# Causal mask and row maximum of an attention kernel as one VectorE instruction per head and tile

### What is the reference?

```python
h = _layernorm(x) * (1 + ca) + sa
q, k, v = ...                       # rotary embedding on q and k
scores = jnp.einsum('bqhd,bkhd->bhqk', q, k) * scale
mask = jnp.tril(jnp.ones((seq_len, seq_len), dtype=bool))[None, None, :, :]
scores = jnp.where(mask, scores, NEG_INF)
weights = jax.nn.softmax(scores, axis=-1)
out = jnp.einsum('bhqk,bkhd->bqhd', weights, v)
...
x = x + ga * attention
h = _layernorm(x) * (1 + cb) + sb
x = x + gb * mixture(h)
```

### What was edited?

The addition of the mask and the reduction, each over both heads of a tile, become one instruction for each head, which computes (scores + mask) * -1 in place over the whole width of the tile and takes the minimum of it. The mask grows from 128 to 512 columns (zeros in front of the triangle). The exponential then has a scale of -1, and waits for its own head's instruction alone.

```diff
-        tri = sb(att, "tri", [P, P])
+        tri = sb(att, "tri", [P, S])
...
-                e.wait_ge(v_max, TB * n + idx + 1)
+                e.wait_ge(v_max, NU * n + unit + 1)
...
                 e.activation(prob[:, unit, 0:w], ps[:, bank_s(idx) + j, 0:w], ACT.Exp,
-                             bias=nmax[:, q.par, idx, j:j + 1],
+                             bias=nmax[:, q.par, idx, j:j + 1], scale=-1.0,
                              accum_out=den[:, q.par, 2 * i + j:2 * i + j + 1]).then_inc(a_exp, 1)
...
-            def dve_mask(e, q, idx):
+            def dve_peak(e, q, unit):
+                idx, j = unit // 2, unit % 2
                 w = (TILES[idx] + 1) * P
-                bank = bank_s(idx)
-                at = TB * q.n + idx + 1
-                e.wait_ge(p_s, at)
-                block_ = ps[:, bank:bank + 2, w - P:w]
-                e.tensor_tensor(block_, block_, tri[:].unsqueeze(1).to_broadcast([P, 2, P]),
-                                op=ALU.add).then_inc(v_tri, 1)
-
-            def dve_max(e, q, idx):
-                w = (TILES[idx] + 1) * P
-                bank = bank_s(idx)
-                e.wait_ge(v_tri, TB * q.n + idx + 1)
-                e.tensor_reduce(nmax[:, q.par, idx, :], ps[:, bank:bank + 2, 0:w], AX.X, ALU.max,
-                                negate=True).then_inc(v_max, 1)
+                e.wait_ge(p_s, TB * q.n + idx + 1)
+                block_ = ps[:, bank_s(idx) + j, 0:w]
+                e.tensor_tensor_reduce(block_, block_, tri[:, S - w:S], -1.0, HIGHEST, ALU.add, ALU.min,
+                                       nmax[:, q.par, idx, j:j + 1]).then_inc(v_max, 1)
...
                 if q1.live:
-                    dve_mask(e, q1, 0)
-                    dve_max(e, q1, 0)
-                    dve_mask(e, q1, 1)
-                    dve_max(e, q1, 1)
+                    dve_peak(e, q1, 0)
+                    dve_peak(e, q1, 1)
+                    dve_peak(e, q1, 2)
+                    dve_peak(e, q1, 3)
...
-        "tri": np.triu(np.full((P, P), MASKED, np.float32), 1),
+        "tri": np.concatenate([np.zeros((P, S - P), np.float32), np.triu(np.full((P, P), MASKED, np.float32), 1)], 1),
```

More of the change, by code:

```diff
@@ L46 @@
 MASKED = -1e30
+HIGHEST = 3e38
 TILES = (3, 0, 2, 1)
@@ L983, in adaln_kernel @@
             (p_qk, p_v, p_s, p_t, p_r, p_vp, p_out, a_exp, a_ev, a_hi, a_v, a_r, a_rep,
-             v_u, v_t, v_tk, v_tri, v_max, v_ev, v_rden, v_ot, g_qk, g_lo, g_wo, d_ur) = (
+             v_u, v_t, v_tk, v_max, v_ev, v_rden, v_ot, g_qk, g_lo, g_wo, d_ur) = (
                 sem("b_" + n) for n in (
                     "pqk", "pv", "ps", "pt", "pr", "pvp", "pout", "aexp", "aev", "ahi", "av", "ar", "arep",
-                    "vu", "vt", "vtk", "vtri", "vmax", "vev", "vrden", "vot", "gqk", "glo", "gwo",
+                    "vu", "vt", "vtk", "vmax", "vev", "vrden", "vot", "gqk", "glo", "gwo",
                     "dur"))
@@ L1319, in dve_slot @@
                 if q2.live:
-                    dve_mask(e, q2, 3)
-                    dve_max(e, q2, 3)
+                    dve_peak(e, q2, 6)
+                    dve_peak(e, q2, 7)
                 if q0.live:
@@ L1343, in dve_slot @@
                 if q1.live:
-                    dve_mask(e, q1, 2)
-                    dve_max(e, q1, 2)
+                    dve_peak(e, q1, 4)
+                    dve_peak(e, q1, 5)
                 if q2.live:
```

### What did one profiled run look like?

How to read it: one execution, slowest core, us unless ns; L and a number is a source line. 1 busy time by engine, 2 the same in 40 slices (tenths; PEclk the granted TensorE clock), 3 DMA queues, 4 the chain that set the end, 5 groups by cost and what they waited for, 6 DMA issues and landing times. The chain is left out here.

```text
span 996.9 us, 21240 instructions
## 1 busy us (share of the span) xinstructions
PE 907.6 (91%) x6278; PEld 659.0 (66%) x6278; DVE 830.6 (83%) x1816; ACT 740.4 (74%) x2070; POOL 570.1 (57%) x687
## 2 busy tenths in 40 slices
PE   5699999999999999999999999999999778999930
PEld 3466667676676677666766767677667556888820
DVE  6588888788988888888888888888998678899847
ACT  4487788878787887788778877787777654777725
POOL 1445456545666477657755675767466356765532
PEclk9799999999999999999999999999999989999975
DMA  8234443333344434433344434333443347899844
GB/s 250 81 93 105 111 109 95 94 93 104 94 109 113 117 99 124 115 93 94 108 118 107 110 112 118 96 100 111 110 108 96 110 162 274 290 317 321 311 136 131
DMA packets 124575, 135.53 MB, mean 136 GB/s; under 512 B 13837, under 2 KB 108571, under 8 KB 120496
## 3 DMA queue, kind: packets, MB, share of 16 engines
q1 hardware_dynamic: 118768, 122.42, 42.5%
q0 software_dynamic: 4544, 8.93, 2.7%
q10 hardware_dynamic: 1152, 2.85, 0.8%
HBM read 51.53 MB, written 39.49 MB: 91 GB/s over the span
## 5 line engine op out<-in xcount | busy, mean ns | idle before, releaser
L1364 POOL TENSOR_TENSOR four<-four 128x512 f32<-128x512 f32 x128 | 161.1, 1280 | 278.7 <-DVE ot L1306 178.2
L1171 ACT ACTIVATE prob<-ps,nmax 128x512 f32<-128x512 f32 (+3 forms) x512 | 264.4, 531 | 51.6 <-DVE nmax L1283 50.9
L1283 DVE TENSOR_REDUCE nmax<-ps 128x2 f32<-128x1024 f32 (+3 forms) x256 | 211.0, 824 | 8.8
L1090 PE MATMUL ps<-ident,prob 128*128 128x128 f32 x1280 | 192.4, 280 | 9.3 <-ACT probt L1192 4.9
L1090 PEld LDWEIGHTS ps<-ident,prob 128*128 128x128 f32 x1280 | 142.3, 141 | 60.3 <-ACT prob L1171 32.8
L1368 POOL TENSOR_TENSOR qk_lo<-four,qk_hi 128x512 fp32r<-128x512 f32 x128 | 163.4, 1300 | 1.5 <-ACT qk_hi L1199 1.5
L1276 DVE TENSOR_TENSOR ps<-ps,tri 128x256 f32<-128x256 f32 x256 | 109.4, 427 | 53.8 <-PE ps L1069 53.3
L1112 PE MATMUL ps<-probt,val 128*64 128x512 f32 (+3 forms) x1024 | 152.6, 440 | 0.0
L1192 ACT COPY probt<-ps 128x512 f32<-128x512 f32 (+2 forms) x256 | 125.2, 524 | 21.1 <-PE ps L1090 21.1
L1199 ACT CAST qk_hi<-four 128x512 fp32r<-128x512 f32 x128 | 79.4, 622 | 79.0 <-POOL four L1364 78.3
L1112 PEld LDWEIGHTS ps<-probt,val 128*64 128x64 f32 x1024 | 68.0, 137 | 74.0 <-issue 59.9
(11 more groups left out here) (276 smaller groups left out, 2241.5 us busy)
## 6 DMA issues: line engine op xcount, KB each, us to landing
four<-four SPq DMA_DIRECT2D x252, 128.0 KB
wt<-parts SPq DMA_DIRECT2D x24, 1024.0 KB, 7.2
slots<-fill SPq DMA_DIRECT2D x64, 288.0 KB, 2.8
parts<-split SPq DMA_DIRECT2D x64, 128.0 KB, 2.3
wq_lo<-parts SPq DMA_DIRECT2D x6, 1024.0 KB, 6.3
hb<-h_hi SPq DMA_DIRECT2D x64, 64.0 KB, 2.3
hb<-h_lo SPq DMA_DIRECT2D x64, 64.0 KB, 2.0
plain<-results SPq DMA_DIRECT2D x8, 512.0 KB, 7.5
```

What stands on the lines that cost most here:

```text
L1090: mm = e.transpose(ps[:, PT + at % 2, at_block * P:(at_block + 1) * P], prob[:, unit, kk * P:(kk + 1) * P], ident[:])
L1171: e.activation(prob[:, unit, 0:w], ps[:, bank_s(idx) + j, 0:w], ACT.Exp, bias=nmax[:, q.par, idx, j:j + 1], accum_out=den[:, q.par, 2 * i ...
L1283: e.tensor_reduce(nmax[:, q.par, idx, :], ps[:, bank:bank + 2, 0:w], AX.X, ALU.max, negate=True).then_inc(v_max, 1)
L1364: e.tensor_tensor(qk[:, cols], tt[:, cols], ur[:, cols], op=ALU.add).then_inc(g_qk, 1)
```

### What were the times without the change?

| what | value |
|---|---|
| median of three executions (lowest, highest) | 997.01 us (994.35, 1002.05) |
| span of the profiled execution | 996.9 us |
| TensorE matmuls busy | 907.6 us, 91% |
| VectorE busy | 830.6 us, 83% |
| ScalarE busy | 740.4 us, 74% |
| GpSimd busy | 570.1 us, 57% |
| 320 to 540 us (attention): TensorE, VectorE, ScalarE busy | 218.17, 191.08, 179.69 of 220.00 us |
| one slot, 400.0 to 411.8 us: TensorE, VectorE, ScalarE busy | 11.71, 10.88, 8.98 of 11.80 us |

### Did it help?

New time over old: 0.9929, so faster.

The changed kernel took 993.97 us (median of 13 executions, 990.0 to 998.24), the kernel before 1000.51 us in the same 13 rounds. The ratio is 0.9929, with a 95% interval of 0.9906 to 0.9952: faster by 0.7%, about 7 us. The profiled execution after has a span of 988.2 us, before 996.9 us.

A forecast was written before the change was run, and what follows sets the result against it. TensorE was taken as nearly always busy, its waits behind the exponential, about 39 us, being all an earlier maximum could give back; about a third of that, 12 us, gave 985 us, range 966 to 1008.

The forecast's parts named there:

- the one forecast: In the attention, an earlier maximum lets the widest tile's first exponential start sooner, so TensorE waits less: 12 us.
- VectorE's saving: Mask addition and reduction, 5.0 us a pair, replaced by eight instructions of about 4.0 us: 0.2 to 1.0 us a slot.
- The first exponential: For the widest tile, it would wait behind one instruction of about 0.8 us and start some 0.8 us sooner.
- 34.1 us of weight loads behind the exponential: TensorE's weight loads in the attention wait 25.5 + 8.6 us for the exponential, over some 56 pairs of heads.
- 39 us over all pairs: The same TensorE waits over all 64 pairs: all that an earlier maximum could give back.
- a third would come back: Of the 39 us about a third, 12 us, as TensorE then meets its own work and the chain through GpSimd.
- The rival named: Half rate or long read-out adds 3 us a slot, VectorE sets the slot, about 1070 us; slower by over 1%: 0.21.

### Why was the prediction right and wrong?

The direction was right and the size was not: 12 us were forecast (997 to 985 us), 0.71% was measured, 993.97 us against 1000.51, about 7 us. The direction owes something to luck, as the larger part of the gain came by another way than the one forecast.

The main cause of the gain is VectorE's order. It reaches the scaling of the attention's result sooner, since the maxima of the first two tiles stand in front of that in its queue: the scaling starts 7.39 us into a slot in place of 7.65 (a slot is the time from one pair's first projection matmul to the next pair's). With a reduction of about 0.65 us put in front of the scaling, and the exponentials still early, the changed kernel took 1.000 times the time before (0.9977 to 1.0022): the whole gain was gone. That reduction also delays the third tile's maxima, but the exponentials behind these waited 0.0 us. With the fused instruction for the last two tiles alone, which stand behind the scaling, the ratio was 0.9989 (0.9965 to 1.0013).

Step by step:

- VectorE's saving was put at 0.2 to 1.0 us a slot, from the duration of similar instructions. It was 60.5 / 64 = 0.95 us. The read-out of the minimum is an instruction of its own of 0.14 us, but the next one starts with it: the two fused instructions of a tile of 512 columns begin 0.61 us apart. The Trainium skill, page "VectorE: DVE Perf Modes", section "Two Vector instructions with no wait between them", says that an instruction with an accumulator output is two instructions; the trace agrees, with two records for each of the 512.
- That saving was said to be worth little by itself, as VectorE counts only where TensorE waits behind its results. This step failed too: what stands behind the shortened instructions in VectorE's queue comes sooner and lets GpSimd and the output product go, which the rows on the exponential don't show, and that is the larger part of the gain.
- The first exponential was to start 0.8 us sooner; it does, by 0.74 us on average.
- The failing step that set the size is the next one: that 34.1 us of weight loads behind the exponential, 39 us over all pairs, are TensorE's waits for VectorE's results, and that a third would come back. Those waits were, for the most part, labels on gaps that exist anyway. The weight load of the third tile's scores had a gap of 0.20 us put down to the exponential before, and has one of 0.17 us put down to nothing after; together with the gaps marked "issue" the idle time of the loads for the transposes and the scores was 72.7 us before, 71.4 us after and still 67.7 us with no maximum at all. The exponential is hidden: TensorE is in its value products and turns to the transposes 2.30 us after their start, in a slot of the kernel before as in one of after; before, the exponential ended 0.19 us ahead of them, just in time. With the exponentials held back to their old place, typical slots stayed about as short as with the change (93.08 us for the eight slots of a batch, 93.23 with the change, 94.03 before). The ratio was 0.9961 (0.9942 to 0.9981), so about 3 of the 7 us went and the larger part stayed; its interval just overlaps the change's (0.9906 to 0.9952). The trace shows that loss in single long slots, where ScalarE's copy of the values came late; that this copy is the cause is argued from one trace.
- Of the 39 us little was to be had in any way: with no maximum at all, 134.1 us less of VectorE than after the change, the ratio was 0.9908 (0.9872 to 0.9944), some 9 us.
- The rival named, a fused instruction at half rate, did not occur: 0.69 to 0.73 us over 512 columns, as a product takes.

Where the rest of VectorE's 0.95 us a slot went is visible in the waits. The scaling can't start before the value products end; it waited for them 4.3 us before and 23.5 us after. VectorE's three waits for TensorE grew by 54.5 us. And GpSimd's rotary sum, let go by the scaling, next meets the rotary DMA: its wait for that rose from 62.8 to 100.8 us, while the one for the scaling fell from 174.6 to 134.0. The step from the scaling to the slot's length, through GpSimd's sum or through the output product, is read from the traces: in the first slot of a batch the output product comes 0.15 us sooner after the third tile's scores, in the fourth the second group of transposes 0.13 us sooner after the widest tile's. A run that took GpSimd's wait away could not isolate it, as other costs came in.

### What carries over to other kernels?

A gap that a profile puts down to a producer is only worth what lies between it and the next thing that the waiting engine needs: look where that engine's own work ends, and whether gaps of the same size stand there without a producer. Where an engine runs a fixed order, look at what stands behind the shortened instruction in its queue, and which other engine that lets go; then at what that engine meets next. A bound is cheap: leave the work out altogether once, and see how much there is to win.

### What did the runs show of the hardware?

VectorE's small router operations of 128x32, a comparison and an addition, took 1.30 and 1.18 us in place of 0.17 to 0.20 us while GpSimd was in a sum over 512 columns, and the scaling of the result began as much later. The Trainium skill, page "SBUF — State Buffer", section "Who interferes with whom", states that a VectorE instruction with two SBUF inputs contends with a GpSimd instruction that reads SBUF; the trace agrees, the operations named have two SBUF inputs, and each lasted about as long as one of GpSimd's two sums (2.50 us for both). Two inputs were not needed for it here: a conversion of 128x8 took 1.16 us in place of 0.17 beside such a sum, and an addition of a constant over 128x4 1.28 us in place of 0.16. The fused instruction has one input in SBUF and one in PSUM, and shows no such thing: over 384 columns, where 122 of its 128 ran beside a GpSimd sum, its mean was 583 ns with GpSimd's wait and 583 ns without.

With GpSimd's wait for the scaling taken out, the kernel before took 1.0222 times its time (1.0187 to 1.0257); the wait that looks needless keeps the two engines apart. Not all of that is the stretched operations themselves. TensorE, which stood idle for up to 2.0 us at a time in front of its output product, was granted a clock of 0.97 of full speed between 320 and 540 us and 0.98 between 540 and 755, in place of 1.00: six times it fell to the lower of its two levels (1.2 in place of 2.4 GHz), each time just after such an idle stretch.
